# Centred embedding weight, one difference for the WKV exponentials, and a new order of the two token chunks

## The edit

The embedding weight is centred over its 256 output channels as it arrives (scaled by 256 less its row sum, the 1/256 being applied at the evacuation), so that `h` comes out without its channel mean. The mean itself is computed apart, by products with the row sums, and is added back inside the late output-mean products. The two exponents that carry the WKV state are both taken from one difference (k - w - pp): ScalarE's Relu gives one, GpSimd's min with zero the other, and the exponential of that difference with a bias gives the gain. GpSimd also applies the first affine of chunk 1. The orders of all engines are rearranged with chunk 0 further ahead; the filling products are fewer, and chunk 1's output projection stands behind the first four value products and directly ahead of its variance.

```diff
-WARM = 9
-WARM_WKV = (12, 8, 8)
-WARM_MIX = 7
+WARM = 7
+WARM_WKV = 9
...
+        wtok_mean = ffn_lo[:, 0, :].bitcast(fp32).rearrange("p (k n) -> p k n", k=PK)
+        hmean = x_lo[:, :, :, :].rearrange("p c b t -> p (c b t)").bitcast(fp32).rearrange("p (c t) -> p c t", c=CH)
...
-        TOKB, MEAN1, VAR1 = (0, 2), (4, 6), (6, 7)
+        TOKB, VAR1 = (0, 2), (6, 7)
+        TOKMB, HMEANB = 5, (0, 1)
         KB, VB, RB = (0, 6), (2, 0), (4, 2)
         WTB = (0, 1, 4, 5, 0, 1, 0, 5, 4)
-        OB, VAR2, RECB, KEYB, VALB = (4, 0), (7, 1), (4, 0), (2, 3), (6, 4)
+        OB, VAR2, RECB, KEYB, VALB = (4, 0), (3, 1), (4, 0), (2, 3), (6, 4)
         MEAN3, VAR3 = (6, 2), (7, 3)
         OMB = (7, 3)
-        MEAN, VAR = (MEAN1, None, MEAN3), (VAR1, VAR2, VAR3)
+        VAR = (VAR1, VAR2, VAR3)
...
-                sp.dma_start(patches[:, 0, j, :], patches_d[:, 0, j, :]).then_inc(dma["in_patch0_%d" % j], 16)
+                sp.dma_start(wtok[:, j, :], wtok_d[:, j, :]).then_inc(dma["in_wtok%d" % j], 16)
...
-            for c in range(CH):
+            def first_column(c):
                 pool.wait_ge(kp_ready, c + 1)
                 pool.tensor_tensor(kp[:, c, :, 0:1].rearrange("p (b i) t -> p b (i t)", b=FB),
                                    kp[:, c, :, 1:2].rearrange("p (b i) t -> p b (i t)", b=FB),
                                    floor[:, :].unsqueeze(2).to_broadcast([P, FB, CI]), ALU.add).then_inc(first_ready, 1)
+
+            def arrival_exponents(c):
+                pool.wait_ge(diff_ready, FB * (c + 1))
+                pool.tensor_scalar(now(ex[1], c), now(gain, c), -1.0, 0.0, ALU.mult, ALU.max).then_inc(arg1_ready, 1)
+
+            def affine_second():
+                pool.wait_ge(norm_ready, CH)
+                for b in range(FB):
+                    pool.tensor_scalar(now(hn, 1, b), imgs(tmp, 1, b), ln1_w[:, b:b + 1], ln1_b[:, b:b + 1], ALU.mult,
+                                       ALU.add).then_inc(hn_pool_ready, 1)
+
+            pool.wait_ge(floor_ready, 1)
+            first_column(0)
+            arrival_exponents(0)
+            affine_second()
+            first_column(1)
+            arrival_exponents(1)
...
-                act.dma_start(wtok[:, j, :], wtok_d[:, j, :]).then_inc(dma["in_wtok%d" % j], 16)
+                act.dma_start(patches[:, 0, j, :], patches_d[:, 0, j, :]).then_inc(dma["in_patch0_%d" % j], 16)
             act.dma_start(vecs[:, :, :], vecs_d).then_inc(dma["in_vecs"], 16)
             act.preload_act_table_set("natural_log_exp_and_others")
+            act.wait_ge(const_ready, 3)
+            for k in range(PK):
+                act.wait_ge(wtok_sum_ready, k + 1)
+                act.activation(wtok_mean[:, k, :], mean_w[:, :], ACT.Copy, scale=wtok_sum[:, k:k + 1])\
+                    .then_inc(wtok_mean_ready, 1)
             act.wait_ge(dma["in_vecs"], 16)
             act.activation(wneg[:, :], decay, ACT.Exp).then_inc(wneg_ready, 1)
-            act.wait_ge(const_ready, 3)
+            act.wait_ge(tok_c_ready, 1)
...
             def embed(c, b):
                 act.wait_ge(tok_done, FB * c + b + 1)
-                act.activation(h[:, c, b, :], bank(TOKB[c] + b), ACT.Identity,
-                               bias=tok_b[:, b:b + 1]).then_inc(h_ready, 1)
+                act.activation(h[:, c, b, :], bank(TOKB[c] + b), ACT.Identity, bias=tok_c[:, b:b + 1],
+                               scale=1.0 / D).then_inc(h_ready, 1)
 
             def square(n, c):
-                if (n, c) in HALVED:
-                    act.wait_ge(dev_half_ready, HALVED.index((n, c)) + 1)
+                if (n, c) == (0, 0):
+                    for b in range(FB):
+                        act.wait_ge(tok_done, b + 1)
+                        act.activation(sq[:, 0, b, :], bank(TOKB[0] + b), ACT.Square, bias=tok_c[:, b:b + 1],
+                                       scale=1.0 / D).then_inc((sq_half_ready, sq_ready)[b], 1)
+                elif n == 0:
+                    act.wait_ge(h_ready, FB)
+                    act.activation(cols(sq, c), cols(h, c), ACT.Square).then_inc(sq_ready, 1)
+                elif (n, c) in HALVED:
+                    act.wait_ge(dev_half_ready, HALVED.index((n, c)))
                     act.activation(sq[:, c, 0, :], dev[:, c, 0, :], ACT.Square).then_inc(sq_half_ready, 1)
-                    act.wait_ge(dev_ready, CH * n + c + 1)
+                    act.wait_ge(dev_ready, CH * (n - 1) + c + 1)
...
-            def centre_out():
+            def centre_out(ks):
                 act.wait_ge(wo_shift_ready, 1)
-                for k in range(FB):
+                for k in ks:
                     act.activation(wo_mean[:, k, :], mean_w[:, :], ACT.Copy, scale=wo_sum[:, k:k + 1])\
                         .then_inc(wo_mean_ready, 1)
                     act.activation(wo[:, k, :], wo[:, k, :], ACT.Identity, bias=wo_shift[:, k:k + 1])\
                         .then_inc(wo_ready, 1)
 
+            def hmean_out(c):
+                act.wait_ge(hmean_done, c + 1)
+                act.activation(hmean[:, c, :], bank(HMEANB[c]), ACT.Identity, bias=tok_mean[:, 0:1])\
+                    .then_inc(hmean_ready, 1)
...
             def exps01(c):
-                act.wait_ge(arg0_ready, FB * (c + 1))
+                act.wait_ge(diff_ready, FB * (c + 1))
+                act.activation(now(ex[0], c), now(gain, c), ACT.Relu).then_inc(arg0_ready, 1)
+                act.wait_ge(arg0_ready, c + 1)
                 act.wait_ge(arg1_ready, c + 1)
-                act.activation(now(ex01, c), now(ex01, c), ACT.Exp).then_inc(exp01_ready, 1)
+                act.activation(now(ex01, c), now(ex01, c), ACT.Exp, scale=-1.0).then_inc(exp01_ready, 1)
 
             def gain_out(c):
-                act.wait_ge(diff_ready, FB * (c + 1))
-                act.activation(now(gain, c), now(gain, c), ACT.Exp).then_inc(gain_ready, 1)
+                if c == 0:
+                    act.wait_ge(bonus_vec_ready, 1)
+                for b in range(FB):
+                    act.activation(now(gain, c, b), now(gain, c, b), ACT.Exp, bias=bonus[:, b:b + 1])\
+                        .then_inc(gain_ready, 1)
...
-            embed(0, 0)
             square(0, 0)
             rstd(0, 0)
             affine(0, 0)
             embed(1, 0)
             embed(1, 1)
+            square(0, 1)
             key_out(0)
-            square(0, 1)
             rstd(0, 1)
+            centre_out((0,))
             exps01(0)
-            affine(0, 1)
+            gain_out(0)
             value_out(0)
-            gain_out(0)
             soft_abs(0, 0)
             soft_exp(0, 0)
+            centre_out((1,))
             joint_log(0)
             soft_neg(0)
             sigmoid_out(0, 0)
-            centre_out()
-            key_out(1)
+            hmean_out(0)
+            hmean_out(1)
             square(1, 0)
             rstd(1, 0)
+            key_out(1)
...
-                dve.tensor_scalar(h[:, c, b, :], bank(TOKB[c] + b), tok_b[:, b:b + 1], None,
+                dve.tensor_scalar(h[:, c, b, :], bank(TOKB[c] + b), 1.0 / D, tok_c[:, b:b + 1], ALU.mult,
                                   ALU.add).then_inc(h_dve_ready, 1)
 
-            def deviation(n, c):
-                dve.wait_ge(mean_done, (0, None, CH)[n] + c + 1)
-                if (n, c) in HALVED:
-                    dve.tensor_tensor(dev[:, c, 0, :], h[:, c, 0, :], bank(MEAN[n][c]), ALU.subtract)\
+            def centre_weights(j):
+                dve.wait_ge(dma["in_wtok%d" % j], 16)
+                dve.tensor_reduce(wtok_sum[:, j:j + 1], wtok[:, j, :], AX.X, ALU.add).then_inc(wtok_sum_ready, 1)
+                dve.wait_ge(wtok_sum_ready, j + 1)
+                dve.tensor_scalar(wtok[:, j, :], wtok[:, j, :], float(D), wtok_sum[:, j:j + 1], ALU.mult, ALU.subtract)\
+                    .then_inc(wtok_ready, 1)
+
+            def centre_bias():
+                dve.wait_ge(tok_mean_done, 1)
+                dve.tensor_copy(tok_mean[:, :], ps[:, TOKMB, 0:1]).then_inc(tok_mean_ready, 1)
+                dve.wait_ge(tok_mean_ready, 1)
+                dve.tensor_scalar(tok_c[:, :], tok_b, tok_mean[:, 0:1], None, ALU.subtract).then_inc(tok_c_ready, 1)
...
             def normalise(n, c):
                 dve.wait_ge(rstd_ready, CH * n + c + 1)
-                dst = (tmp, xv, dev)[n]
-                dve.tensor_tensor(cols(dst, c), cols(dev, c), twice(lnr[:, c, 1 if n == 0 else 0, :]), ALU.mult)\
+                if (n, c) == (0, 0):
+                    dve.wait_ge(h_dve_ready, FB)
+                dst, centred = ((tmp, h), (xv, dev), (dev, dev))[n]
+                dve.tensor_tensor(cols(dst, c), cols(centred, c), twice(lnr[:, c, 1 if n == 0 else 0, :]), ALU.mult)\
                     .then_inc(norm_ready, 1)
 
             def outer_norm(c):
                 dve.wait_ge(rstd_ready, c + 1)
-                dve.tensor_tensor(cols(x0, c), cols(dev, c), twice(lnr[:, c, 0, :]), ALU.mult)\
```

(172 more changed lines are left out.)

19 lines of the change are left out of this document (1 added, 18 removed).

## The program it belongs to

```python
h = patches @ W.T + b                       # 768 -> 256
x = layernorm(h)                            # no weight or bias
n = layernorm(x, ln1_w, ln1_b); nn = time_shift(n)
xk, xv, xr = (n * m + nn * (1 - m) for m in (tmk, tmv, tmr))
k, v, sr = xk @ Wk.T, xv @ Wv.T, sigmoid(xr @ Wr.T)
# per channel, over time, w = -exp(time_decay), u = time_first, aa = bb = 0, pp = -1e38:
#   qq  = max(pp, u + k);  y = (exp(pp-qq)*aa + exp(u+k-qq)*v) / (exp(pp-qq)*bb + exp(u+k-qq))
#   qq2 = max(pp + w, k);  aa = exp(pp+w-qq2)*aa + exp(k-qq2)*v
#                          bb = exp(pp+w-qq2)*bb + exp(k-qq2);  pp = qq2
x = x + (sr * y) @ Wo.T
n = layernorm(x, ln2_w, ln2_b); nn = time_shift(n)
xk, xr = (n * m + nn * (1 - m) for m in (ftmk, ftmr))
x = x + sigmoid(xr @ Wrec.T) * (square(relu(xk @ Wkey.T)) @ Wval.T)
h = h + x
return h + quantised_ffn(layernorm(h))
```

## Baseline

| | |
|---|---|
| time, median of 3 runs | 149.99 us (149.82 to 150.02) |
| profiled execution, its own time | 150.37 us |
| its span | 148.6 us |
| busy share of the span | TensorE 88%, VectorE 80%, ScalarE 55%, GpSimd 16% |
| VectorE busy, 17.03 to 60.90 us | 42.79 of 43.87 us |
| TensorE busy, 35 to 40 us | 2.47 of 5.00 us |
| TensorE busy, 50 to 60 and 60 to 80 us | 10.00 of 10.00 and 20.00 of 20.00 us |
| chain that ended last, shares | TensorE 62%, VectorE 23%, GpSimd 5%, ScalarE 4% |

### Its profile

How to read it: one execution, slowest core, us unless ns; L and a number is a source line. 1 busy time by engine, 2 the same in 40 slices (tenths; PEclk the granted TensorE clock), 3 DMA queues, 4 the chain that set the end, 5 groups by cost and what they waited for, 6 DMA issues and landing times.

```text
span 148.6 us, 1980 instructions
## 1 busy us (share of the span) xinstructions
PE 130.5 (88%) x691; PEld 103.5 (70%) x691; DVE 119.2 (80%) x214; ACT 81.5 (55%) x157; POOL 23.7 (16%) x47
## 2 busy tenths in 40 slices
PE   6999989997699899999999998999999047399992
PEld 6876757896478577777777776778786037298771
DVE  0043498999999999689999969995568997998973
ACT  0303633784536868780478128966678585914400
POOL 3000000000000000000000000100059996852000
PEclk9999999999999999999999999999999955557999
DMA  4999992000000000000000000000000000000004
GB/s 146 350 392 421 422 415 99 4 0 0 0 2 0 0 7 0 0 0 0 0 0 4 0 0 0 0 0 4 0 0 2 0 0 4 0 0 0 0 0 159
DMA packets 4040, 9.03 MB, mean 61 GB/s; under 512 B 576, under 2 KB 2624, under 8 KB 3776
## 3 DMA queue, kind: packets, MB, share of 16 engines
q1 hardware_dynamic: 3024, 8.13, 14.2%
q10 hardware_dynamic: 1008, 0.80, 1.7%
HBM read 8.34 MB, written 0.59 MB: 60 GB/s over the span
## 4 chain that ended last, share of the span: by engine, by line
PE 62%; DVE 23%; issue 5%; POOL 5%; ACT 4%; POOLq 0%; DVEq 0%; ACTq 0%
PE ps L1051 16%; PE ps L1231 10%; PE ps L1142 7%; PE ps L1313 4%; PE ps L1308 4%; PE ps L1309 4%; PE ps L1069 4%; PE ps L1060 4%; DVE mx L989 3%; PE ps L1156 2%; DVE arena L981 2%; DVE mx L965 1%; DVE arena L729 1%; PE ps L1188 1%; DVE arena L736 1%
## 5 line engine op out<-in xcount | busy, mean ns | idle before, releaser
L1142 PE MATMUL ps<-mean_w 128*128 128x128 f32 x136 | 22.4, 334 | 5.8 <-POOL arena L347 2.5
L1142 PEld LDWEIGHTS ps<-mean_w 128*128 128x128 f32 x136 | 21.4, 245 | 7.0 <-POOL arena L347 2.9
L1051 PE MATMUL ps<-xk,wkey 128*128 128x288 f32 x64 | 16.1, 407 | 0.0
L1231 PE MATMUL ps<-front,wval 128*128 128x288 f32 x64 | 16.0, 406 | 0.0
L1051 PEld LDWEIGHTS ps<-xk,wkey 128*128 128x128 f32 x64 | 12.1, 190 | 3.6 <-issue 0.4
L1231 PEld LDWEIGHTS ps<-front,wval 128*128 128x128 f32 x64 | 12.2, 190 | 3.4
L578 ACT ACTIVATE arena<-ps,wrow 128x288 f32<-128x288 f32 x24 | 11.5, 497 | 4.3 <-PE ps L1313 4.3
L1308 PE MATMUL ps<-x_hi,ffn_hi 128*128 128x288 f16 x48 | 12.7, 286 | 0.0
L1309 PE MATMUL ps<-x_hi,ffn_lo 128*128 128x288 f16 x48 | 12.7, 286 | 0.0
L477 ACT ACTIVATE front<-ps 128x288 f32<-128x288 f32 x16 | 6.5, 409 | 8.8 <-PE ps L1051 8.6
L1313 PE MATMUL ps<-x_lo,ffn_hi 128*128 128x288 f16 x48 | 9.8, 286 | 0.0
(11 more groups left out here) (168 smaller groups left out, 310.3 us busy)
## 6 DMA issues: line engine op xcount, KB each, us to landing
wkey<-wkey_dram SPq DMA_DIRECT2D x1, 1024.0 KB, 10.7
wval<-wval_dram SPq DMA_DIRECT2D x1, 1024.0 KB, 12.6
front<-patches_dram SPq DMA_DIRECT2D x6, 144.0 KB, 4.0
front<-patches_dram SPq DMA_DIRECT2D x1, 864.0 KB, 6.3
front<-wtok_dram ACTq DMA_DIRECT2D x6, 128.0 KB, 4.2
ffn_raw<-wgate_dram SPq DMA_DIRECT2D x1, 768.0 KB, 8.4
ffn_raw<-wup_dram SPq DMA_DIRECT2D x1, 768.0 KB, 14.0
ffn_raw<-wdown_dram SPq DMA_DIRECT2D x1, 768.0 KB, 15.3
```

The costliest lines, as they stand in the source:

```text
L1051: last = pe.matmul(dst, w[:, k, m * P:(m + 1) * P], src[:, c, k, :], start=(k == 0), stop=(k == blocks - 1))
L1142: pe.matmul(ps[:, b, 0:P], mean_w[:, :], mean_w[:, :], start=True, stop=True)
L1231: last = pe.matmul(bank(VALB[c] + m), wval[:, k, m * P:(m + 1) * P], hidden[:, k, c * CT:(c + 1) * CT], start=(k == 0), stop=(k == HK - 1))
```

## Timing with the edit

The kernel now needs 6.9% more time.

| | before | after |
|---|---|---|
| time, median | 149.91 us (149.58 to 150.02) | 160.36 us (160.17 to 160.75) |
| ratio, 95% interval | | 1.069 (1.065 to 1.073) |
| span of the profiled execution | 148.6 us | 158.5 us |
| first scan starts | 24.66 us | 22.32 us |
| TensorE's second mixing block starts | 48.97 us | 48.32 us |

What follows compares the result with a forecast made beforehand. VectorE was taken to bound the kernel up to 49 us, then TensorE, filled by the second mixing block's projections. Terms -4 + 1.3 + 1.7 + 0.3 were summed to about -1 us, 149.0 us; predicted 148.9 us, range 146.9 to 150.7.

Steps and rivals of the forecast that it cites:

- The sum, -4 + 1.3 + 1.7 + 0.3, about -1 us: Whole kernel: earlier filled stretch, fifth key tile hole, variance hole and identity products, in that order, giving 149.0 us.
- The first scan comes 2.5 us earlier: VectorE's first scan, at 24.66 us before, starts 2.5 us earlier, with the 1.75 us block maxima moved behind it.
- TensorE's filled stretch starts about 4 us earlier: TensorE's run of second mixing block projections, from 48.97 us before, starts at 45 us.
- An extra ScalarE and GpSimd step then stand in the exponentials' path: Per chunk, the one difference adds these steps ahead of the exponentials; no size given in the sum.
- The spared VectorE instructions are a gain: Per chunk, one difference instead of two takes a 0.94 us pair and a 0.75 us subtraction from VectorE.
- A hole of 1 to 1.5 us at the fifth key tile: TensorE waits there because ScalarE evacuates the third key tile only behind the logarithm of chunk 1's joint denominator.
- A hole of about 1.7 us ahead of chunk 1's variance: TensorE waits through residual, square and fold, as no value products stand between output projection and variance.
- 0.3 us for the identity products: Two identity products in the late output means add about 0.3 us.
- The way to slower: GpSimd's pass and ScalarE's in-order queue delay chunk 0's exponentials by a further 2 us: 150.8 us; slower, chance 0.22.

Runs made afterwards that it cites:

- the mended new order: The order of the best version, 148.99 us; with the old two differences in place of the one it took 151.12 us.
- the best version: Changed kernel with VectorE's min-with-zero, receptance reads before exponentials, output projection before value products, 17 filling products, second block maxima before chunk 0's second normalisation: 148.99 us.

## Looking back

### Why the prediction was wrong

The forecast was 148.9 us (146.9 to 150.7), faster; measured were 160.36 us against 149.91 us. The step that failed is the sum of gain and holes. Its gain, 4 us from an earlier start of TensorE's filled stretch, measured 0.65 us. Its hole of 1.3 us was put at the fifth key tile, while the changed kernel had 4.77 us at the first. And it had no term for TensorE's clock behind a hole. The main cause is that ScalarE's queue lets go of TensorE's PSUM banks too late. The first channel-mixing key tile needs the banks of chunk 1's receptance product, and ScalarE reads these only after chunk 1's exponentials, which wait for GpSimd's 2.33 us pass. TensorE stands still for 4.77 us and then runs at 1.2 GHz, so that 32 passes take 10.92 instead of 8.00 us. Before, the first key tile did not wait. With the two reads put ahead of the exponentials the kernel took 155.93 us; with the pass on VectorE (0.46 us) 154.51 us; with filling products in both of TensorE's holes 155.65 us.

Step by step:

- *The sum, -4 + 1.3 + 1.7 + 0.3, about -1 us.* The terms add up to -0.7 us, which makes 149.3 and not 149.0 us. Against a loss of 10.4 us this is nothing.
- *The first scan comes 2.5 us earlier.* Right: 22.32 against 24.66 us. (Its start varied from 21.60 to 22.39 us among ten kernels that are alike up to there.) The centring alone in the kernel before brought the scan to 22.73 us and the kernel to 148.82 us, a ratio of 0.990.
- *TensorE's filled stretch starts about 4 us earlier.* Wrong: 0.65 us. Of the scan's 2.34 us all were still there when chunk 0's gated output was ready (37.14 against 39.56 us). But TensorE had idled 3.45 us, since fewer filling products stood there, and took up the output projection at the lower clock, 3.87 us for what takes 2.18. The prediction had the removed filling products in the diff and gave them no price. With filling products in both holes and nothing else changed the stretch started at 46.40 us (its first scan had come 0.62 us earlier too), with GpSimd's pass on VectorE alone at 46.86 us. With 17 filling products there, that pass on VectorE, ScalarE's reads put forward and the output projection ahead of the value products it started at 45.08 us, which is the time that was forecast.
- *An extra ScalarE and GpSimd step then stand in the exponentials' path.* Named, but it had no term in the sum. GpSimd's step is 2.14 to 2.33 us, 4.7 to 5 times VectorE's 0.46 us. In the kernel before GpSimd took 0.67 to 1.30 us on average for one-input operations with 16-bit integer outputs on tiles of the same size, and 1.67 us for a two-input fp32 one; all of them are below what this step took.
- *The spared VectorE instructions are a gain.* Only where VectorE has nothing to wait for. Alone in the kernel before the one difference took 151.65 us, a ratio of 1.010 (1.003 to 1.017), and VectorE waited for ScalarE in three places, 1.01, 0.38 and 1.21 us. The last wait lies where that build had also moved a VectorE step, so how much of the loss is the difference's own is not shown; in the mended new order it is worth 2.1 us (148.99 against 151.12 us).
- *A hole of 1 to 1.5 us at the fifth key tile.* In the changed kernel it did not appear. It came up with ScalarE's reads put forward and the pass on VectorE, at 0.62 us, and went when chunk 1's joint denominator came earlier, so the mechanism is real and smaller. Two waits ahead of it were missed. The third tile waits for the first one to be emptied behind the exponentials, 2.94 us with ScalarE's reads put forward and 1.09 us with the pass on VectorE as well. And the first tile waits 4.77 us; I had not looked at what else lived in banks 2 and 3. Before, ScalarE was done with them at 50.61 us and TensorE came to them at 51.10 us: half a microsecond of slack, which the row of the wait did not show because there was no wait.
- *A hole of about 1.7 us ahead of chunk 1's variance.* Right: 1.75 us, and 1.9 us came back with the four value products between (152.88 to 150.95 us).
- *0.3 us for the identity products.* Too small: each pair takes 0.49 us, 0.97 us in all.
- *The way to slower*: GpSimd's pass and ScalarE's queue were named for chunk 0 and at 2 us, which gave 150.8 us, just outside the stated range. The larger part was chunk 1, where the same two hold TensorE's banks for 4.77 us, and the clock added 2.92 us.

The account: the block's start brings -0.65 us; the holes 4.77 and 1.75 us; the clock behind the keys' hole 2.92 us; what is left of the stretch 0.42 us, which no row shows as one wait; the late products and what follows about 0.7 us. That makes 9.9 us, the difference of the spans. With filling products in both holes, no wait taken away and no order changed, the kernel took 155.65 us, so the clock's whole share is 4.7 us. With the second hole alone filled it took 157.04 us, so about 1.4 us of the share belong to the first hole; they are hidden in the block's start.

What stays open: the one difference was not tried in the old order with every VectorE step left in its place, and ScalarE's emptying of the first key tile was not put ahead of its exponentials, which the 1.08 us hole of the best version asks for.

### What to carry to other kernels

When a change lengthens a step on an in-order queue, list everything behind it in that queue and ask who waits for each item, also where the trace of before shows no wait: a wait with half a microsecond of slack is invisible until it is exceeded. Look at a PSUM bank's last reader as carefully as the data of the next product. Price a TensorE hole together with what runs behind it, and when filling products are removed, price the hole that they filled; a saving on one engine counts only if that engine does not then wait for another.

### What the runs showed of the hardware that I had not expected

- GpSimd took 2.14 us for a two-step `tensor_scalar` (multiply, maximum) over 128x576 fp32 elements in rows of 36, VectorE 0.46 us; this was the first of its two passes, 2.14 us with VectorE busy and 2.14 us with VectorE idle; the second took 2.33 us. The Trainium skill ("GPSIMD Engine Reference", section 4.1, Engine selection) calls GpSimd's one-input elementwise work roughly line-rate; for this operation the measurement says otherwise, and it decides.
- While GpSimd worked, some VectorE instructions with two SBUF inputs took longer. In the kernel after, beside GpSimd's affine pass:

```profile
33.87 2.66 POOL L327 TENSOR_SCALAR hn<-tmp,vecs 128x288 f32<-128x288 f32 x2 [6.95 <-DVE tmp L772]
...
34.34 0.75 DVE L831 SCALAR_TENSOR_TENSOR arena<-arena 128x576 f32<-128x576 f32 x1
35.13 0.94 DVE L835 TENSOR_TENSOR arena<-arena 128x576 f32<-128x576 f32 x1
36.11 1.03 DVE L857 TENSOR_TENSOR tmp<-arena 128x576 f32<-128x576 f32 x1
```

  The last two take 0.75 to 0.76 us in the kernel before. A mix pair took 1.35 instead of 0.94 us beside GpSimd's second pass over the difference; the block maxima, with one input, kept their 1.74 us. The Trainium skill ("SBUF — State Buffer", section "SBUF: two separate sides") tells of a port pair that VectorE instructions with two SBUF inputs and GpSimd lock against each other for a whole instruction. L857 fits it: GpSimd's affine ends at 36.53 us and L857 0.61 us later. The mix pair does not, since it ended at 50.30 us and the pass at 51.46 us. Nor does L831: it has two SBUF inputs as well, began 0.47 us after the affine, took its usual 0.75 us and was over while GpSimd's first instruction (1.60 us) still ran. No run was made to settle this.
- An idle time did not by its length alone tell whether the clock would fall: after 3.01 us ahead of the keys it stayed full (8.00 us for the 32 passes), after 4.77 us it fell, and after 2.00 us ahead of the output projection, in the same kernel as the 3.01 us, it fell too (2.91 us for 8 passes, and a granted clock of 0.50 from 38 to 40 us). The same 4.77 us cost differently in the kernel with the block maxima moved: the 32 passes took 9.41 instead of 10.92 us.

```profile
56.12 9.41 PE L1115 MATMUL ps<-xk,wkey 128*128 128x288 f32 x32 [4.77 <-ACT xr L483]
```
